# Early-fusion block: the routed tokens' low halves subtracted on another engine, new order tables, and reordered loads

## The chip, the cores and the metric

One Trainium2 chip, one of its cores. The time is device microseconds (us) of one execution; the kernel before was timed three times, and one more execution was profiled.

## The reference, cut to what matters

64 images are cut into 196 patches each, embedded to 192 columns, and joined with 32 text tokens to 229 tokens. One attention block (six heads, rotary queries and keys, a decay mask instead of a softmax, group norm, a gate) and one mixture of experts (eight experts, two per token, and a shared one) follow.

```
h = concat([patch_embed(x), txt])                     # (64, 229, 192)
h = h + attention(layernorm(h))
xt = layernorm(h)
w, idx = gate(xt)                                     # softmax, two of four groups, two of eight experts
routed = sum over the two of  w * (swiglu((xt W1 + B1) * (xt W3 + B3)) W2 + B2)
h = h + routed + shared_ffn(xt)
```

## The kernel before, in words

The work goes by pairs of images: 32 pairs, one per **turn**. In turn p, attention runs on pair p, the embedding on pair p+1, the gate and the shared expert on pair p-1, and the routed experts on tiles of 128 tokens that earlier pairs have filled. A token's row is scattered by an indirect DMA of GpSimd into its experts' regions of a buffer in memory (`slots`); seven full tiles per turn are fetched back in two rounds, four tiles and three (`fetch.0` to `fetch.6`); their results are added into the output by indirect DMAs (`add`, L849), each of which waits until the one before has landed. What is left over after the last pair is a **flush** of 27 tiles.

Each engine has one program. Its order within a turn is written out by hand in a table: `TENSOR`, `SCALAR`, `VECTOR`, `GPSIMD`, `SYNC`. A step is a name with its indices; `.late` says that the step belongs to the turn before. Engines meet only at semaphores, so a step that waits holds up all that stands behind it in its own table. Turns 4 to 30 are a loop, the others are written out. The flush has tables of its own (`FLUSH_TENSOR` and so on).

The matmuls are made more precise by splitting an operand into a rounded high half and the rest, the low half. For a round of routed tiles: `x_in` transposes the fetched rows into the PSUM banks 2 and 3 of `psF` (L1691, L1696); `x_hi` copies them, rounded and negated, to `xtA_hi`, `xtB`, `xtZ` on ScalarE (L1004, L1006, L1007); `x_low` adds the negated high half to the same banks with two matmuls by an identity (L1554, L1556, in the helper `less_hi`); `x_lo` copies what is left to `xtA_lo` and `xtB` on ScalarE (L1026, L1028); then `up.2` to `up.5` may run (L1520 to L1524). There are two rounds per turn, of 512 and 384 columns, from turn 2 on, and seven rounds in the flush: 69 in all. `up` of a group of two tiles is followed by `half` (ScalarE, L1041), `prod` (L1433), `clip_e`, `clip_o`, `lin` (VectorE), `tanh` (ScalarE), `glu` (VectorE, L1455), `g_turn` (TensorE, L1722), `g_copy` (ScalarE, L1055), `down` (L1731), and `scaled` (ScalarE, L1062), after which the tiles' `add` may go. `fate` (VectorE, L1421 to L1425) reads the tiles' combine weights and token numbers out of the fetched rows.

Attention's part of a turn: `project` (L1500 to L1515), `change` (ScalarE, L925 and L926), `cos`, `sin` (VectorE, L1173, L1180) and `by_sin` (GpSimd, L805) for the rotation, `value` (L932), `score`, `masked` (L1187), `mix`, `head_sums`, `gate_in`, and `attn_out` (L1643). The next pair's embedding closes the turn: `embed` (L1536), `tokens`, `stats_1`, `rstd_1`, `norm_1` (L898), `turn_1`, `hi_1`, `low_1`, `lo_1` (L1012, L1014), and the next turn's `project.0`. The pair's own second norm goes `stats_2`, `rstd_2` (L821), `norm_2`, `turn_2`, `hi_2`, `low_2`, `lo_2`, and `up.0` and `up.1` of the shared expert.

Ahead of the turns the weights are loaded by SyncE in twelve pieces, pieces 0 to 3 for attention and 4 to 11 for the experts. ScalarE rounds each (`split_piece`, L865), VectorE subtracts (L1086, L1091); pieces 7 to 11 reuse the room of pieces 4 to 10, and their loads wait for VectorE (`s_wlo`). Before turn 0 TensorE waits for all constants of attention and for all twelve pieces:

```
pe.wait_ge(s_attn_const, 16 * ATTN_CONSTS)
pe.wait_ge(s_wlo, 2 * len(PIECES))
```

Of the kernel before, what the change touches and what calls it, by code (L numbers as in the profile page):

```python
# [164 lines left out]
def in_order(table):  # L165
# [32 lines left out]
    pick.38.late  pick.39.late  pick.40.late  pick.41.late  pick.42.late  cos.0  sin.0  cos.1  sin.1  pick.43.late  # L198
    cos.2  sin.2  cos.3  sin.3  cos.4  pick.0  cos.5  prod.0  sin.4  clip_e.0  sin.5  clip_o.0  cos.6  pick.1  cos.7
    sin.6  sin.7  lin.0  pick.2  cos.8  prod.1  cos.9  pick.3  glu.0  sin.8  sin.9  masked.0.0  pick.4  cos.10  # L200
    masked.0.1  pick.5  clip_o.1  cos.11  masked.1.0  pick.6  clip_e.1  pick.7  sin.10  pick.8  lin.1  pick.9
    masked.1.1  pick.11  fate.0  pick.12  glu.1  pick.13  sin.11  pick.14  pick.15  prod.2  pick.17  clip_o.2
    clip_e.2  finish.0  masked.2.0  masked.2.1  lin.2  pick.18  masked.3.0  glu.2  pick.19  prod.3  masked.3.1
    clip_e.3  finish.1  masked.4.0  pick.20  clip_o.3  pick.21  masked.4.1  lin.3  pick.22  pick.23  masked.5.0
    pick.24  pick.25  glu.3  pick.26  masked.5.1  variance.0  variance.1  pick.27  pick.28  variance.2  factors.0
    fate.1  factors.1  factors.2  prod.4  pick.29  clip_o.4  gate_mul.0  clip_e.4  lin.4  glu.4  tokens.0  gate_mul.1
    pick.30  pick.31  gate_mul.2  pick.32  tokens.1  stats_1  prod.5  pick.33  add_attn.0  pick.34  clip_e.5  pick.35
# [1654 lines left out]
```

## Time and profile before

| | us |
|---|---|
| three timed runs | 2602.42, 2603.39, 2604.65 |
| the profiled execution, its own time | 2602.28 |
| its span, first to last instruction | 2600.5 |
| TensorE busy | 2248.6 (86%) |
| VectorE busy | 1583.2 (61%) |
| ScalarE busy | 1588.0 (61%) |
| GpSimd busy | 1310.1 (50%) |

Busy times are unions of instructions over the span, so an engine with a low share may still be the one that is waited for in a stage. A matmul's row overlaps the next one's: the cost of one is the distance between starts.

### The profile page before, as it was taken

To read this page: it belongs to the slowest core of one execution; us is meant where nothing else is said; L and a number is where in the kernel's file an instruction comes from. 1 tells how busy PE (TensorE), PEld (TensorE's weight loads), DVE (VectorE), ACT (ScalarE), POOL (GpSimd) and SP (SyncE) were. 2 spreads that over 40 slices of the span, in tenths; PEclk is the share of its full clock that TensorE was granted. 3 is DMA by queue.
4 is the path that set the end of the run, shared out by engine and by line. 5 is a ranking of instruction groups with operands and counts; after the bars stand their busy time and mean duration, and the time that the engine had idled before them with its cause. 6 is when DMAs were issued, how large, how long until landed. Compare 5 with 4: busy or idle time off the path is not lost. (4 is left out here: it accounts for less than half of the span.)

```text
span 2600.5 us, 50823 instructions
## 1 busy us (share of the span) xinstructions
PE 2248.6 (86%) x12886; PEld 1962.9 (75%) x12886; DVE 1583.2 (61%) x4999; ACT 1588.0 (61%) x3904; POOL 1310.1 (50%) x1154
## 2 busy tenths in 40 slices
PE   4789999889999998999899899999999898987564
PEld 3678878778888877888788788778788777876453
DVE  4556667666667667666666666666667667664221
ACT  3446666666666666666666666666666666664232
POOL 1244555655555555665555555665555555654233
PEclk7899999999999999999999999999999999998576
DMA  6301222222212222222212222222212222211222
GB/s 168 83 29 52 56 56 50 51 59 58 56 39 51 54 54 49 52 59 58 56 37 53 55 53 50 53 59 58 56 39 51 54 54 48 53 39 41 58 47 28
DMA packets 161393, 141.44 MB, mean 54 GB/s; under 512 B 20188, under 2 KB 154525, under 8 KB 161342
## 3 DMA queue, kind: packets, MB, share of 16 engines
q1 hardware_dynamic: 113630, 89.85, 12.9%
q0 software_dynamic: 47712, 50.98, 11.3%
q8 instruction: 23, 0.38, 0.1%
q14 instruction: 28, 0.23, 0.0%
HBM read 78.56 MB, written 65.91 MB: 56 GB/s over the span
## 5 line engine op out<-in xcount | busy, mean ns | idle before, releaser
L805 POOL TENSOR_TENSOR swap<-swap,rot_tab 128x458 f32<-128x458 f32 x384 | 452.3, 1223 | 209.5 <-ACT swap L926 202.8
L838 POOL DMA_INDIRECT slots<-x2row,index x254 | 251.9, 992 | 602.6 <-DVE heads L1398 472.5
L849 POOL DMA_INDIRECT out<-hb,tile_id x217 | 358.8, 1653 | 229.7 <-ACT hb L1062 102.8
L1173 DVE TENSOR_TENSOR qk<-psA,rot_tab 128x458 f32<-128x458 f32 x384 | 242.7, 632 | 215.3 <-ACT swap L926 208.5
L1180 DVE TENSOR_TENSOR qk<-qk,swap 128x458 f32<-128x458 f32 x384 | 274.7, 729 | 63.3 <-POOL swap L805 62.0
L925 ACT ACTIVATE swap<-psA 64x458 f32<-64x458 f32 x384 | 211.7, 551 | 127.5 <-DVE qk L1180 104.6
L1536 PE MATMUL psF<-w_tok,patch 128*128 128x192 f32 (+1 forms) x1536 | 258.9, 329 | 4.6 <-DMA patch<-in_patches 4.6
L1536 PEld LDWEIGHTS psF<-w_tok,patch 128*128 128x128 f32 (+1 forms) x1536 | 253.6, 179 | 5.5 <-DMA patch<-in_patches 5.3
L1731 PE MATMUL psF<-w,gT 97*128 (+1 forms) x744 | 182.6, 367 | 84.8 <-ACT gT L1055 51.0
L1041 ACT ACTIVATE hb<-psF 128x384 f32<-128x384 f32 x202 | 94.2, 466 | 230.0 <-PE psF L1524 183.2
L1604 PE MATMUL psA<-qk 128*128 128x229 f32 x768 | 220.5, 369 | 2.6 <-DVE prob L1187 2.6
L1500 PE MATMUL psA<-x1A_hi,wA_hi 128*128 128x458 f32 x480 | 198.7, 414 | 25.9 <-DMA w_o<-in_w_o 12.5
L1731 PEld LDWEIGHTS psF<-w,gT 97*128 97x128 f32 x744 | 122.8, 199 | 123.0 <-issue 115.1
L926 ACT ACTIVATE swap<-psA 64x458 f32<-64x458 f32 x384 | 209.6, 546 | 9.3
L1433 DVE TENSOR_TENSOR hb<-psF,hb 128x384 f32<-128x384 f32 x202 | 105.3, 521 | 140.5 <-ACT hb L1041 127.8
L1055 ACT ACTIVATE gT<-psF 96x256 f32<-96x256 f32 x202 | 72.4, 359 | 190.8 <-PE psF L1722 190.0
L1501 PE MATMUL psA<-x1A_hi,wA_lo 128*128 128x458 f32 x480 | 184.3, 384 | 0.0
L1503 PE MATMUL psA<-x1B,wB_hi 128*128 128x458 f32 x480 | 184.3, 384 | 0.0
L1502 PE MATMUL psA<-x1A_lo,wA_hi 128*128 128x458 f32 x480 | 183.2, 382 | 0.0
L1605 PEld LDWEIGHTS psA<-qk 128*128 128x128 f32 x768 | 145.7, 190 | 2.7
L1643 PE MATMUL psF<-w_o,qk 128*128 128x192 f32 x768 | 136.0, 336 | 9.9 <-POOL qk L817 9.9
L1621 PE MATMUL psA<-prob,val 128*64 128x229 f32 (+1 forms) x768 | 141.4, 313 | 3.6 <-ACT val L932 1.3
(250 smaller groups left out, 5984.6 us busy)
## 6 DMA issues: line engine op xcount, KB each, us to landing
patch<-in_patches SPq DMA_DIRECT2D x32, 1176.0 KB, 6.5
xt<-slots SPq DMA_DIRECT2D x244, 100.5 KB, 2.4
out<-hid SPq DMA_DIRECT2D x64, 96.0 KB
out<-hid SPq DMA_DIRECT2D x64, 75.8 KB
slots<-x2row,index POOLq DMA_INDIRECT x254, 2.5
slots<-in_c_fill SPq DMA_DIRECT2D x36, 100.5 KB, 2.5
out<-hb,tile_id POOLq DMA_INDIRECT x217, 3.6
hid<-in_txt SPq DMA_DIRECT2D x64, 24.0 KB
```

The source lines that it names most:

```text
L805: nc.gpsimd.tensor_tensor(s, s, rot_tab[:, k:k + 1, :].to_broadcast([P, 2, T]), ALU.mult).then_inc(s_sin, 1)
L838: nc.gpsimd.indirect_dma_start(slots, bass.IndirectOffsetOnAxis(ap=index[:, slot, c:c + 1], axis=0), x2row[:, c, :], None).then_inc(s_scat ...
L849: nc.gpsimd.indirect_dma_start(out_rows, bass.IndirectOffsetOnAxis(ap=tokens_of[:, j:j + 1], axis=0), hb[:, buffer_of(p, g), j % 2, :], No ...
L925: nc.scalar.activation(swap[0:64, n % 2, :], bank[64:P, 0:TT], ACT.Copy).then_inc(s_swap, 1)
L926: nc.scalar.activation(swap[64:P, n % 2, :], bank[0:64, 0:TT], ACT.Copy).then_inc(s_swap, 1)
L1173: nc.vector.tensor_tensor(qk[:, n, :].rearrange("p (b t) -> p b t", b=2), psA[:, n % 4, 0:TT].rearrange("p (b t) -> p b t", b=2), rot_tab[ ...
L1180: nc.vector.tensor_tensor(qk[:, n, :], qk[:, n, :], swap[:, n % 2, :], ALU.add).then_inc(s_rot, 1)
L1500: nc.tensor.matmul(out, wA_hi[:, w], x1A_hi[:, :], start=True, stop=False)
L1501: nc.tensor.matmul(out, wA_lo[:, w], x1A_hi[:, :], start=False, stop=False)
L1536: last = nc.tensor.matmul(psF[0:m, 2 + b, k * D:(k + 1) * D], patch[:, 2 * c + b, t0:t0 + m], w_tok[:, c, :], start=(c == 0), stop=(c == P ...
L1604: nc.tensor.matmul(psA[:, b, 0:T], k[:, t0:t0 + P], q[:, t0:t0 + T], start=True, stop=True)
L1731: last = nc.tensor.matmul(psF[:, 3, k * D:(k + 1) * D], gT[:, half_of(p, i), k * P:(k + 1) * P], w_2[:, w], start=True, stop=True)
```

## The change

`x_low` goes, with its semaphore. `x_lo` moves from ScalarE to VectorE, where one instruction takes the PSUM bank and the rounded copy and writes minus the first minus the second, in two parts (128 partitions, then 64), each behind `x_hi`'s copies. All five order tables are new. In the preamble the loads of pieces 2 to 6 are put right behind the first patches' load and ahead of the constants, pieces 7 to 11 behind the constants of attention; ScalarE rounds pieces 7 to 9 ahead of the first pair's normalisation; TensorE waits for four pieces before turn 0 in place of twelve (it waits for all before turn 1, as before). In the flush `fate` of the first round no longer waits for the last turn's `scaled` and `add`: the flush's weights have a room of their own.

```diff
 TENSOR = in_order("""
-    project.0  project.1  turn_2.late  project.2  project.3  low_2.late  project.4  project.5  up.0  project.6
-    project.7  up.1  project.8  project.9  project.10  project.11  project.12  project.13  score.0.0  g_turn.0
-    score.0.1  score.1.0  x_in.0  score.1.1  project.14  x_low.0  score.2.0  project.15  up.2  mix.0.0  g_turn.1
-    score.2.1  mix.0.1  down.0  up.3  score.3.0  score.3.1  mix.1.0  down.1  g_turn.2  score.4.0  mix.1.1  pos
-    score.4.1  score.5.0  down.2  score.5.1  gate_in.0  g_turn.3  mix.2.0  mix.2.1  x_in.1  gate_in.1  head_sums
-    x_low.1  gate_in.2  up.4  embed.0  embed.1  g_turn.4  up.5  attn_out.0  attn_out.1  down.3  turn_1  down.4
-    g_turn.5  low_1  down.5
+    project.0  project.1  project.2  project.3  turn_2.late  project.4  project.5  project.6  project.7  low_2.late
+    project.8  project.9  up.0  project.10  up.1  project.11  project.12  score.0.0  project.13  score.0.1  project.14
+    g_turn.0  score.1.0  x_in.0  project.15  score.1.1  score.2.0  mix.0.0  up.2  score.2.1  down.0  mix.0.1
+    score.3.0  up.3  g_turn.1  score.3.1  score.4.0  down.1  mix.1.0  g_turn.2  score.4.1  mix.1.1  pos  score.5.0
+    down.2  score.5.1  mix.2.0  gate_in.0  mix.2.1  g_turn.3  gate_in.1  x_in.1  gate_in.2  head_sums  embed.0  up.4
+    embed.1  up.5  down.3  attn_out.0  attn_out.1  g_turn.4  turn_1  g_turn.5  down.4  low_1  down.5
 """)
 SCALAR = in_order("""
-    lo_1.late  norm_2.late  change.0  scaled.5.late  change.1  hi_2.late  change.2  change.3  lo_2.late  change.4
...
-    value.1  change.10  g_copy.0  change.11  x_hi.0  x_lo.0  tanh.1  value.2  value.3  half.2  g_copy.1  retained.0
+    change.0  change.1  norm_2.late  change.2  change.3  hi_2.late  change.4  change.5  lo_2.late  change.6  change.7
+    half.0  logits.0  change.8  change.9  logits.1  value.0  half.1  change.10  exp  value.1  tanh.0  change.11
+    value.2  g_copy.0  x_hi.0  value.3  half.2  tanh.1  g_copy.1  half.3  tanh.2  retained.0  g_copy.2  scaled.2
...
 VECTOR = in_order("""
...
+    pick.8  sin.10  pick.9  masked.1.0  pick.11  x_lo.0  pick.12  masked.1.1  masked.2.0  sin.11  clip_e.1  clip_o.1
...
+    pick.27  pick.28  x_lo.1  variance.0  variance.1  gate_mul.0  gate_mul.1  variance.2  pick.29  factors.0  pick.30
...
 GPSIMD = in_order("""
-    rstd_2.late  add.3.late  by_sin.0  by_sin.1  by_sin.2  by_sin.3  add.4.late  by_sin.4  by_sin.5  add.5.late
-    by_sin.6  by_sin.7  by_sin.8  by_sin.9  add.6.late  by_sin.10  by_sin.11  scatter.0  scatter.1  add.0  scatter.2
-    gn_rstd  add.1  scatter.3  scatter.4  gated.0  gated.1  gated.2  scatter.5  scatter.6  rstd_1  scatter.7  add.2
+    add.2.late  scatter.5.late  scatter.6.late  scatter.7.late  add.3.late  rstd_2.late  by_sin.0  by_sin.1
+    add.4.late  by_sin.2  by_sin.3  by_sin.4  by_sin.5  add.5.late  by_sin.6  by_sin.7  add.6.late  by_sin.8  by_sin.9
+    by_sin.10  by_sin.11  scatter.0  add.0  scatter.1  gn_rstd  add.1  scatter.2  scatter.3  gated.0  gated.1  gated.2
+    scatter.4  rstd_1
 """)
 SYNC = in_order("""
-    fetch.0  fetch.1  fetch.2  fetch.3  load  store.0  fetch.4  store.1  fetch.5  fetch.6  text
+    fetch.0  fetch.1  fetch.2  fetch.3  store.0  load  fetch.4  fetch.5  fetch.6  store.1  text
 """)
...
-FLUSH_TENSOR = [("x_in", 0), ("x_low", 0)] + flush_order([("up", 0), ("x_in", 0), ("x_low", 0), ("g_turn", 1), ("down", 1)])
+FLUSH_TENSOR = [("x_in", 0)] + flush_order([("up", 0), ("x_in", 0), ("g_turn", 1), ("down", 1)])
...
-    ("prod", 0), ("clip_e", 0), ("clip_o", 0), ("lin", 0), ("fate", 0), ("glu", 0)])
+FLUSH_VECTOR = [("x_lo", 0), ("fate", 0)] + flush_order([
+    ("prod", 0), ("clip_e", 0), ("clip_o", 0), ("lin", 0), ("x_lo", 0), ("fate", 0), ("glu", 0)])
...
-                for i in range(2, ATTN_PIECES + FFN_STAGES):
-                    load_piece(i)
                 const(s_attn_const, gn[:, GN_IN, :], a["gn_wb"])
                 const(s_attn_const, rot_tab[:, :, :], a["c_rot"])
-                for i in range(ATTN_PIECES + FFN_STAGES, 2 * len(PIECES)):
-                    load_piece(i)
                 const(s_attn_const, mask[:, :, :], a["c_mask"])
                 const(s_attn_const, heads64[:, :], a["c_heads"])
                 const(s_attn_const, w_o[:, :, :], a["w_o"])
+                for i in range(ATTN_PIECES + FFN_STAGES, 2 * len(PIECES)):
+                    load_piece(i)
...
+                if not later(p):
+                    for i in range(2, ATTN_PIECES + FFN_STAGES):
+                        load_piece(i)
...
+            for i in range(ATTN_PIECES + FFN_STAGES, ATTN_PIECES + 2 * FFN_STAGES):
+                split_piece(i)
...
-                    if not turn_is(p, 2):
-                        dve.wait_ge(s_scaled_y, routed(LAST if turn_is(p, FLUSH) else p - 1, GROUPS - 1))
-                        dve.wait_ge(s_add, 16 * tiles_done(LAST if turn_is(p, FLUSH) else p - 1, TILES - 1))
+                    if not turn_is(p, 2) and not turn_is(p, FLUSH):
+                        dve.wait_ge(s_scaled_y, routed(p - 1, GROUPS - 1))
+                        dve.wait_ge(s_add, 16 * tiles_done(p - 1, TILES - 1))
...
+            def lo_half(out, bank, hi):
+
+                return nc.vector.scalar_tensor_tensor(out, bank, -1.0, hi.bitcast(F32), ALU.mult, ALU.subtract)
+
+            def x_lo(p, a):
+                n = len(round_tiles(p, a)) * P
+                done = 3 * (rounds_done(p, a) - 1)
+                dve.wait_ge(s_xhi, done + 1)
+                lo_half(xtA_lo[:, 0:n], psF[:, 2, 0:n], xtA_hi[:, 0:n]).then_inc(s_xlo, 1)
+                dve.wait_ge(s_xhi, done + 3)
+                lo_half(xtB[DB:P, 0:n], psF[0:DB, 3, 0:n], xtB[0:DB, 0:n]).then_inc(s_xlo, 1)
...
-                pe.wait_ge(s_wlo, 2 * len(PIECES))
+                pe.wait_ge(s_wlo, ATTN_PIECES)
...
-            def x_low(p, a):
-                n = len(round_tiles(p, a)) * P
-                less_hi(psF[:, 2, 0:n], psF[:, 3, 0:n], xtA_hi[:, 0:n], xtZ[:, 0:n], slice(DB, P), s_xhi,
-                        3 * (rounds_done(p, a) - 1), 3, s_xlow)
```

The new tables also move other steps: on VectorE `stats_2` goes from the end of a turn to the start of the next (`stats_2.late`), picks 38 to 41 go the other way; on ScalarE `copy` moves from ahead of `g_copy.3` to behind `half.4`, `scaled.5` and `lo_1` to the end of their own turn.

## Rows read from the trace of the kernel before

**Rows 1.** The page: busy time (share of the span) xinstructions of each engine.

```profile
PE 2248.6 (86%) x12886; PEld 1962.9 (75%) x12886; DVE 1583.2 (61%) x4999; ACT 1588.0 (61%) x3904; POOL 1310.1 (50%) x1154
```

**Rows 2.** Turns 2 to 30: us, busy PE PEld DVE ACT POOL, clock, DMA, GB/s.

```profile
193.40:2312.40 2119.00, 1940.95 (x11484) 1707.64 (x11484) 1390.08 (x4438) 1392.75 (x3450) 1146.17 (x1011) 0.99 0.23 52
```

**Rows 3.** Waits of TensorE, 52 to 2312 us: total, times, longest.

```profile
PE psF L1731 <- DVE hid L1239: 24.6, 29, 0.8
...
PE psF L1691 <- ACT gT L1055: 20.1, 31, 0.7
...
PE psA L1500 <- DMA w_o<-in_w_o: 12.5, 1, 12.5
...
PE psF L1556 <- ACT x L1007: 0.6, 2, 0.3
```

**Rows 4.** Timeline of TensorE in one turn: start, us, line, operation.

```profile
1097.01 0.39 PE L1554 MATMUL psF<-x,ident 128*128 128x512 f32 x1
...
1097.47 0.55 PE L1604 MATMUL psA<-qk 128*128 128x229 f32 x2
...
1118.29 0.42 PE L1554 MATMUL psF<-x,ident 128*128 128x384 f32 x1
...
1119.05 0.38 PE L1500 MATMUL psA<-x1A_hi,wA_hi 128*128 128x458 f32 x1
```

**Rows 5.** Single lines' instructions: ns shortest/median/longest, first and last start; one group's mean.

```profile
L1214 DVE SCALAR_TENSOR_TENSOR qk<-qk,psA x96: 611/622/633, 100.4 to 2374.0; 128x458 f32<-128x458 f32 x96
...
L1026 ACT ACTIVATE x<-psF x69: 491/597/598, 220.9 to 2560.9; 128x512 fp32r<-128x512 f32 x37, 128x384 fp32r<-128x384 f32 x32
...
L932 ACT ACTIVATE val<-psA 128x384 f32<-128x384 f32 x128 | 58.9, 485 | 34.1 <-PE psA L1515 34.1
```

**Rows 6.** Timeline of the preamble.

```profile
18.79 0.36 DVE L1098 TENSOR_TENSOR embed<-embed,hid 128x192 f32<-128x192 f32 x1 [8.67 <-DMA swap<-in_c_ident]
...
20.82 1.16 ACT L865 ACTIVATE wA_hi<-qk 128x1152 fp32r<-128x1152 f32 x1 [12.07 <-DMA qk<-in_w_stack]
...
32.10 0.16 DVE L1153 TENSOR_TENSOR rstd<-mv,rstd 128x4 f32<-128x4 f32 x1
...
33.77 1.86 ACT L898 ACTIVATE normed<-hid,mv,rstd 128x192 f32<-128x192 f32 x4 [5.60 <-POOL mv L799]
...
39.79 0.55 ACT L1014 ACTIVATE x1B<-psA 64x458 fp32r<-64x458 f32 x1 [0.15 <-PE psA L1556]
...
52.21 0.75 PE L1500 MATMUL psA<-x1A_hi,wA_hi 128*128 128x458 f32 x1 [12.46 <-DMA w_o<-in_w_o]
```

**Rows 7.** SyncE's queue (timeline): piece 10 and the second pair's patches; then their first matmul.

```profile
42.40 0.33 SPq L669 DMA_DIRECT2D qk<-in_w_stack  x1
...
89.67 0.62 SPq L727 DMA_DIRECT2D patch<-in_patches  x1
...
96.24 9.61 PE L1536 MATMUL psF<-w_tok,patch 128*128 128x192 f32 x48 [2.02 <-DMA patch<-in_patches]
```

**Rows 8.** Timeline from the last turn into the flush.

```profile
2458.45 0.49 ACT L1041 ACTIVATE hb<-psF 128x384 f32<-128x384 f32 x1 [3.86 <-PE psF L1524]
...
2465.57 0.19 DVE L1421 TENSOR_TENSOR place<-xt,qk 128x32 f32<-128x32 f32 x1 [20.19 <-DMA out<-hb,tile_id]
...
2465.90 0.55 DVE L1433 TENSOR_TENSOR hb<-psF,hb 128x384 f32<-128x384 f32 x1
...
2461.89 1.54 POOL L849 DMA_INDIRECT out<-hb,tile_id  x1 [2.77 <-issue]
2480.81 1.54 POOL L849 DMA_INDIRECT out<-hb,qk  x1 [17.38 <-ACT hb L1062]
...
2593.97 1.54 POOL L849 DMA_INDIRECT out<-hb,qk  x1 [2.73 <-issue]
```

More of the change, by code:

```diff
@@ L188 @@
+    value.2  g_copy.0  x_hi.0  value.3  half.2  tanh.1  g_copy.1  half.3  tanh.2  retained.0  g_copy.2  scaled.2
+    tanh.3  retained.1  g_copy.3  retained.2  x_hi.1  gate_tanh.0  gate_tanh.1  gate_tanh.2  scale_b.0  half.4  copy
+    scale_a.0  scale_a.1  scale_b.1  scale_a.2  scale_b.2  scaled.3  half.5  tanh.4  norm_1  tanh.5  g_copy.4  hi_1
+    g_copy.5  scaled.4  lo_1  scaled.5
 """)
@@ L197 @@
 VECTOR = in_order("""
[L198 to L207, printed above, removed]
@@ L208 @@
-    add_attn.1  clip_o.5  pick.36  lin.5  stats_2  glu.5  pick.37
+    pick.42.late  stats_2.late  pick.43.late  cos.0  cos.1  sin.0  pick.0  sin.1  cos.2  cos.3  sin.2  sin.3  cos.4
+    cos.5  sin.4  sin.5  cos.6  cos.7  prod.0  sin.6  clip_o.0  clip_e.0  sin.7  lin.0  cos.8  pick.1  cos.9  sin.8
+    sin.9  pick.2  masked.0.0  cos.10  pick.3  pick.4  pick.5  glu.0  pick.6  masked.0.1  prod.1  pick.7  cos.11
+    pick.8  sin.10  pick.9  masked.1.0  pick.11  x_lo.0  pick.12  masked.1.1  masked.2.0  sin.11  clip_e.1  clip_o.1
@@ new lines @@
+    pick.13  lin.1  pick.14  prod.2  masked.2.1  pick.15  clip_e.2  masked.3.0  glu.1  clip_o.2  pick.17  lin.2
+    finish.0  masked.3.1  fate.0  pick.18  glu.2  pick.19  finish.1  masked.4.0  prod.3  masked.4.1  clip_o.3
+    clip_e.3  pick.20  lin.3  pick.21  masked.5.0  pick.22  glu.3  pick.23  masked.5.1  pick.24  pick.25  pick.26
+    pick.27  pick.28  x_lo.1  variance.0  variance.1  gate_mul.0  gate_mul.1  variance.2  pick.29  factors.0  pick.30
+    factors.1  factors.2  prod.4  pick.31  clip_o.4  pick.32  clip_e.4  pick.33  gate_mul.2  tokens.0  tokens.1
@@ L209 @@
+    stats_1  lin.4  prod.5  clip_e.5  pick.34  add_attn.0  pick.35  pick.36  pick.37  glu.4  clip_o.5  lin.5  pick.38
+    glu.5  pick.39  pick.40  add_attn.1  pick.41  fate.1
 """)
 GPSIMD = in_order("""
-    rstd_2.late  add.3.late  by_sin.0  by_sin.1  by_sin.2  by_sin.3  add.4.late  by_sin.4  by_sin.5  add.5.late
-    by_sin.6  by_sin.7  by_sin.8  by_sin.9  add.6.late  by_sin.10  by_sin.11  scatter.0  scatter.1  add.0  scatter.2
-    gn_rstd  add.1  scatter.3  scatter.4  gated.0  gated.1  gated.2  scatter.5  scatter.6  rstd_1  scatter.7  add.2
+    add.2.late  scatter.5.late  scatter.6.late  scatter.7.late  add.3.late  rstd_2.late  by_sin.0  by_sin.1
@@ L870, in _ @@
             nc.scalar.activation(ident[:, :], swap[:, 0, 0:P], ACT.Copy).then_inc(s_ident, 1)
+            for i in range(ATTN_PIECES + FFN_STAGES, ATTN_PIECES + 2 * FFN_STAGES):
+                split_piece(i)
             def before_attention():
-                for i in range(ATTN_PIECES + FFN_STAGES, 2 * len(PIECES)):
+                for i in range(ATTN_PIECES + 2 * FFN_STAGES, 2 * len(PIECES)):
                     split_piece(i)
@@ L1067, in _ @@
                     {"hi_1": hi_1, "norm_1": norm_1, "norm_2": norm_2, "copy": copy, "change": change, "value": value, "retained": retained, "gate_tanh": gate_tanh,
-                     "scale_a": scale_a, "scale_b": scale_b, "hi_2": hi_2, "logits": logits, "exp": exp, "x_hi": x_hi, "half": half, "lo_1": lo_1, "lo_2": lo_2, "x_lo": x_lo,
+                     "scale_a": scale_a, "scale_b": scale_b, "hi_2": hi_2, "logits": logits, "exp": exp, "x_hi": x_hi, "half": half, "lo_1": lo_1, "lo_2": lo_2,
                      "tanh": tanh, "g_copy": g_copy, "scaled": scaled},
@@ L1462, in finish @@
                                         ALU.add).then_inc(s_out, 1)
+            def lo_half(out, bank, hi):
[7 more added lines that the diff above has]
+                lo_half(xtB[DB:P, 0:n], psF[0:DB, 3, 0:n], xtB[0:DB, 0:n]).then_inc(s_xlo, 1)
             program(dve, VECTOR, FLUSH_VECTOR,
-                    {"tokens": tokens, "stats_1": stats_1, "cos": cos, "sin": sin,
+                    {"x_lo": x_lo, "tokens": tokens, "stats_1": stats_1, "cos": cos, "sin": sin,
                      "masked": masked, "variance": variance,
@@ L1752, in _ @@
                      "head_sums": head_sums, "gate_in": gate_in, "attn_out": attn_out, "turn_2": turn_2,
-                     "x_in": x_in, "low_1": low_1, "low_2": low_2, "x_low": x_low, "up": up, "g_turn": g_turn, "down": down, "pos": pos},
+                     "x_in": x_in, "low_1": low_1, "low_2": low_2, "up": up, "g_turn": g_turn, "down": down, "pos": pos},
                     before_attention, before_experts, before_flush)
```

17 lines of the change are left out of this document (2 added, 15 removed).

## The prediction

> **What bounds the kernel now.** I read the page first: TensorE is busy 86% of the span, no other engine over 61% [rows 1]. That is an average, so next came the busy times by stretch. The reader is to see there that 29 of the turns take 2119.0 us, 73.07 each, at a granted clock of 0.99 of full speed, with TensorE busy 1940.95 and VectorE 1390.08, 66% [rows 2]. So four fifths of the time pass in a stage where TensorE sets the pace. Then the waits of TensorE: in a turn it stops for some tenths of a microsecond at a time (0.85 before `down.3`, 0.65 before `x_in.1`), and `x_low` hardly ever waits for its copies [rows 3]. The preamble and the flush are bounded otherwise. Before turn 0 TensorE stands idle for 12.46 us until `w_o` has landed, though what it will multiply was ready at 40.34 [rows 6]. The flush is a chain on GpSimd's queue: its 27 adds start between 2480.81 and 2593.97, (2593.97 - 2480.81) / 26 = 4.35 us apart, each behind the landing of the one before, and the end of the kernel hangs on the last [rows 8]. The end therefore comes as early as the first add does. The three parts are priced one by one; the sum is made against the profiled execution's 2602.3, which is 1.1 below the median of the timed runs.
>
> **A turn: `x_low` off TensorE.** The cost of a matmul is the distance to the next start. `x_low.0` holds the engine from 1097.01 to 1097.47 and `x_low.1` from 1118.29 to 1119.05: 0.46 + 0.76 = 1.22 us per turn [rows 4]. On ScalarE the four copies of `x_lo` go, two of 0.597 us and two of about 0.49 [rows 5]: 2.2 us, worth nothing by themselves, since ScalarE is 66% busy in a turn [rows 2]. VectorE gets four instructions. The trace has none of this form; the nearest row is the gate's, also a scalar_tensor_tensor with one operand in PSUM, 622 ns at 458 columns and 633 at most in 96 [rows 5]. Scaled by columns that is 0.70 twice and 0.52 twice, 2.4 us per turn; from below, with part of it fixed, 0.62 and 0.5, 2.2 us. I take 2.4. VectorE goes from 47.9 to 50.4 of 73 us, so it is no bound by its sum; what counts is where it stands in the queue.
>
> **A turn: the new tables.** What they give: `x_in.1` now has `gate_in.1` between itself and `g_turn.3`, and ScalarE's `copy` no longer stands ahead of `g_copy.3`, so the 20.1 / 31 = 0.65 us wait there should go; `down.3` goes ahead of `attn_out`, so its wait for the second `add_attn`, 24.6 / 29 = 0.85 us, has no cause left [rows 3]. What they take: `score.0.0` and `score.0.1` now stand directly behind `project.12` and `project.13`, while each must wait for the `value` copy that empties its bank, 0.485 us [rows 5] and two semaphores, some 0.7 us each, and the second of these copies queues on ScalarE behind `half.1`, `change.10` and `exp`. `turn_2` moves two projections back, but its norm waits longer: `stats_2` now follows `add_attn.1`, `fate.1` and two picks, and `rstd_2` stands on GpSimd behind two adds and three scatters. I count these as even: 1.5 given, 1.5 to 2 taken, with earlier rounds of `up` on the giving side. That leaves 1.2 us per turn. Bounds: everything given and nothing taken is 1.22 + 0.65 + 0.85 = 2.7, of which I keep 2.3; nothing gained at all is 0. Times 29 turns: 35 us, between 0 and 67.
>
> **The preamble.** VectorE's first use of the constants is at 18.79, and piece 2, loaded behind them, is in at 20.82 [rows 6]; now the pieces are ahead. The bytes that have to be in before VectorE has done its five subtractions and `tokens` are the same, only the last to come are now the constants in place of the pieces: VectorE then subtracts five pieces in a row and comes to `tokens` about when it did.
> The Trainium skill speaks against this step (DMA: Bandwidth & Descriptors, section Queues, rings and completion order): on each DMA engine the descriptors of one queue are consumed in ring order, so small constants put behind 2.4 MB of weights wait for all of them. The trace agrees as far as it shows it, piece 2 coming in 2.0 us after the constants that were issued ahead of it. By the rule `tokens` would be up to some 2 us later, and the sum smaller by that.
> `norm_1` starts at 33.77, 1.67 after VectorE's last statistic began [rows 6]; three roundings of 0.9 us now stand ahead of it on ScalarE, in time in which that engine sat idle (5.60 us). The chain to `lo_1` ends at 39.79 + 0.55 as before. There TensorE may start: the constants of attention, issued before piece 7 now, should be in, and four pieces are. That is 52.21 - 40.3 = 11.9 us earlier. It isn't all kept, for SyncE must still issue everything up to the second pair's patches, which TensorE waited 2.02 us for at 96.24 [rows 7]. Piece 10's load left at 42.40 when VectorE had subtracted piece 7; VectorE can now do that right behind `stats_1`, at about 32.3 + 1.1 = 33.4. From there to the patches' issue it was 89.67 - 42.40 = 47.3 us, less three constants that now go earlier, at 0.33 to 0.62 us per issue [rows 7] 1.0 to 1.9, of which I take 1.6: 79.1, or 10.6 us sooner. I take 10. Bounds: 12 if the queue runs faster with fewer things waiting, 4 if ScalarE's roundings hold up `norm_1` for late pieces and the rest is lost to a longer turn 0.
>
> **The last turn and the flush.** VectorE sits 20.19 us before the flush's first `fate`, until the last turn's adds have landed at 2465.57, and `prod` of the first group follows at 2465.90 though its input was copied by 2458.45 + 0.49 [rows 8]. Without the wait `prod` goes at 2459.0, 6.9 us earlier. What is late next is the rest of the first group, 2480.81 - 2465.90 = 14.9 us up to its add, in which stands the second round's `x_low` and its copies, some 1.5 us net. More than 18.92 - 4.35 = 14.6 us (the distance of the two adds, less the ordinary one) can't be won, as the add chain itself is next. In the last turn `fetch.4` to `fetch.6` no longer queue behind a store, and two rounds of `x_low` go, for some 3 us; against that the last three scatters stand behind `add.2` on GpSimd, and the flush's first fetch waits for them. I take 11; bounds 5 (those scatters hold the fetch by 4 to 5 us) and 14.6.
>
> **The sum.** 2602.3 - 35 - 10 - 11 = 2546.3 for the profiled execution; with the 1.1 of the median 2547.
>
> **The rivals.**
> (a) The tables give back what TensorE saved: the two scores' waits and a late `turn_2` cost the 1.22. For it: 1.4 us of new waits can be named, and those that go are guesses from a table. Against: the waits that go have rows. Time: 2603 - 21 = 2582.
> (b) The tables win on both sides, 2.3 us per turn: 2603 - 67 - 21 = 2515. For it: both named waits have rows; against: as above.
> (c) Slower. `x_lo.0` stands on VectorE between two picks, ahead of `masked.1.1`, `masked.2.0` and `sin.11`, and waits for `x_hi`'s third copy, three times 0.6 us on ScalarE behind `value.2` and `g_copy.0`. If ScalarE comes late to `x_hi.0`, the whole VectorE queue stands, then `up.2`, `score.2.1` and `mix` behind it. A late ScalarE by 0.9 us, VectorE's 0.7 and the two scores' 1.4 are 3.0 against the saving of 1.2: +1.8 per turn, 52 in all, less 21: 2634. It decides from a loss of 21 / 29 = 0.72 us per turn on. Against: `project.15`, two scores and `mix.0.0` stand between `x_in.0` and `up.2`, some 2.7 us, and VectorE has a third of its time free.
> (d) The change of the flush does nothing, as the adds would have held the first one anyway, and the preamble is held by the patches: 6 us in place of 21, 2562. Against: 14.6 us of slack in the adds' chain are in the rows.
>
> **How the numbers follow.** The forecast has 0.57, (a) 0.18, (b) 0.11, (c) 0.10, (d) 0.04. The time is the forecast's, 2547. Its own range, from the bounds of its terms without the tables' extremes, is 2530 to 2568. To leave out no more than two in ten, the range must take in (a) and (b) but not (c): with (a) at its worse bounds for preamble and flush 2588, with (b) rounded down 2512. A difference under 0.2%, 5 us, is about what this measurement can't tell from none. Slower by more than that is (c), 0.10; same is the tail between (a) and (c), 0.03; faster is the rest, 0.87.
>
> **What would show it.** A turn of 71.9 us in place of 73.07, with no L1554 or L1556 on `x`; the two scores behind `value` as new waits of TensorE, the waits before `down.3` and `x_in.1` gone. VectorE's new instruction at 0.6 to 0.7 us. TensorE's first projection near 41, the patches' issue near 79. The flush's first add some 6 us after the last turn's last one, and 27 adds 4.35 us apart as before. The prediction is wrong if a turn is longer than 73, if `x_lo` appears as what `up.2` waits for by more than half a microsecond, or if turn 0 lengthens by what the preamble gave.

## The result and the profile after

The changed kernel takes 2534.04 us (median of 4 runs, 2532.67 to 2535.39), the kernel before 2604.02 beside it: a ratio of 0.973, 95% interval 0.9716 to 0.9745. The forecast was 2547. The profiled execution has a span of 2532.8 us, 67.7 less than before's 2600.5.

Where the 67.7 went is read from the busy times by stretch: turns 0 and 1, turns 2 to 30, the rest up to the flush's first add, the flush. The columns are those of [rows 2].

```profile
47.30:183.40 136.10, 111.52 (x598) 94.91 (x598) 81.97 (x219) 71.21 (x171) 54.18 (x54) 0.93 0.27 59
183.40:2260.70 2077.30, 1941.38 (x11368) 1699.95 (x11368) 1415.18 (x4553) 1317.47 (x3335) 1134.68 (x1010) 0.98 0.24 53
2260.70:2414.30 153.60, 108.14 (x504) 89.07 (x505) 73.90 (x247) 64.54 (x162) 64.48 (x55) 0.77 0.25 49
2414.30:2532.80 118.50, 57.72 (x219) 50.87 (x217) 30.26 (x85) 30.58 (x77) 41.79 (x27) 0.69 0.27 39
```

Against before: turn 2 starts 193.40 - 183.40 = 10.0 sooner; 29 turns take 2119.0 - 2077.3 = 41.7 less, 71.63 each in place of 73.07 [rows 2]; from there to the flush's first add it is 153.6 in place of 2480.8 - 2312.4 = 168.4, 14.8 less; the flush after it gives 1.2. The granted clock of the turns is 0.98, a little lower than before. TensorE is busy as long as before, 1941.38 us in place of 1940.95, though `x_low` is gone; what a turn has less of is TensorE's idle time, (2077.30 - 1941.38) / 29 = 4.69 us in place of 6.14 [rows 2].

The waits of TensorE, 330 to 2230 us (total, times, longest), are others than in [rows 3]:

```profile
PE psF L1552 <- ACT x2row L900: 32.2, 27, 1.2
PE psA L1605 <- ACT val L934: 31.5, 54, 0.7
PE psF L1732 <- ACT hb L1056: 15.1, 26, 0.6
...
PE psF L1732 <- DVE hid L1233: 5.6, 26, 0.3
```

The wait of `x_in.1` is gone and that of `down.3` is down from 0.85 to 0.2. New are those of the first two scores for `value`, 0.58 each. `turn_2` waits 32.2 / 27 = 1.19 a turn for its norm; the kernel before waited there too, 17.5 / 26 = 0.67, for `scaled`. `down.5` waits 0.58 for `scaled`. Three lines of the same view of the kernel before:

```profile
PE psF L1520 <- DVE hb L1433: 22.5, 14, 1.7
PE psF L1546 <- ACT hb L1062: 17.5, 21, 1.2
PE psF L1520 <- ACT x2B L1020: 15.5, 26, 1.5
```

Of the waits of the shared expert's `up` (L1520), 0.87 and 0.60 a turn, 9.8 / 27 = 0.36 is left after. No wait of `up` for `x_lo` appears. The new instruction on VectorE in turns 2 to 30, by shape (busy, mean ns, idle before):

```profile
L1460 DVE SCALAR_TENSOR_TENSOR x<-psF,x 64x512 fp32r<-64x512 f32 x29 | 19.8, 684 | 2.8
L1460 DVE SCALAR_TENSOR_TENSOR x<-psF,x 128x512 fp32r<-128x512 f32 x29 | 19.5, 674 | 0.0
L1460 DVE SCALAR_TENSOR_TENSOR x<-psF,x 128x384 fp32r<-128x384 f32 x29 | 16.2, 558 | 85.7 <-ACT x L1006 85.7
L1460 DVE SCALAR_TENSOR_TENSOR x<-psF,x 64x384 fp32r<-64x384 f32 x29 | 16.0, 551 | 9.0 <-ACT x L1009 9.0
```

That is 2.47 us a turn, against 2.4 forecast. VectorE stands 85.7 / 29 = 3.0 us a turn ahead of the second round, and the view of TensorE's waits names no step that waits for it.

The preamble (timeline of three engines), beside [rows 6]:

```profile
27.50 0.36 DVE L1092 TENSOR_TENSOR embed<-embed,hid 128x192 f32<-128x192 f32 x1 [16.47 <-DMA swap<-in_c_ident]
36.82 0.15 DVE L1147 TENSOR_TENSOR rstd<-mv,rstd 128x4 f32<-128x4 f32 x1
38.73 0.93 ACT L865 ACTIVATE wA_hi<-val 128x866 fp32r<-128x866 f32 x1 [1.34 <-DMA val<-in_w_stack]
40.60 1.85 ACT L900 ACTIVATE normed<-hid,mv,rstd 128x192 f32<-128x192 f32 x4
47.30 0.72 PE L1506 MATMUL psA<-x1A_hi,wA_hi 128*128 128x458 f32 x1 [0.73 <-ACT x1B L1016]
```

SyncE's queue: the issue of the last token constant in the kernel before, then after, behind the two issues ahead of it; and the second pair's patches after, beside [rows 7].

```profile
12.77 0.43 SPq L658 DMA_DIRECT2D swap<-in_c_ident  x1
...
13.10 8.95 SPq L657 DMA_DIRECT2D hid<-in_tok_b  x2
22.09 0.43 SPq L657 DMA_DIRECT2D swap<-in_c_ident  x1
...
86.00 0.62 SPq L724 DMA_DIRECT2D patch<-in_patches  x1
```

And the end, beside [rows 8]: the last turn's last add, the flush's first add, its last.

```profile
2402.99 1.55 POOL L849 DMA_INDIRECT out<-hb,tile_id  x1 [2.65 <-issue]
2414.27 1.55 POOL L849 DMA_INDIRECT out<-hb,qk  x1 [9.73 <-ACT hb L1056]
2526.51 1.54 POOL L849 DMA_INDIRECT out<-hb,qk  x1 [2.65 <-issue]
```

The gap between the two stages is 11.28 us in place of 18.92, and the flush's adds are 4.32 apart.

### The profile page after: what moved, and what is told of

It reads as the page before. It is cut to its first block and busy times, and to the rows that moved or that the text cites. A ratio compares the mean times of both kernels' runs of the same rounds, so it can differ in the third digit from the quotient of the medians.

```text
span 2532.8 us, 50493 instructions
## 1 busy us (share of the span) xinstructions
PE 2233.4 (88%) x12748; PEld 1947.5 (77%) x12748; DVE 1621.6 (64%) x5137; ACT 1500.6 (59%) x3766; POOL 1297.5 (51%) x1154
## 5 line engine op out<-in xcount | busy, mean ns | idle before, releaser
L805 POOL TENSOR_TENSOR swap<-swap,rot_tab 128x458 f32<-128x458 f32 x384 | 436.1, 1188 | 212.2 <-ACT swap L928 209.6
L1174 DVE TENSOR_TENSOR qk<-qk,swap 128x458 f32<-128x458 f32 x384 | 289.9, 775 | 0.0
L1542 PE MATMUL psF<-w_tok,patch 128*128 128x192 f32 (+1 forms) x1536 | 266.7, 331 | 5.3 <-DMA patch<-in_patches 5.2
L1506 PE MATMUL psA<-x1A_hi,wA_hi 128*128 128x458 f32 x480 | 213.9, 446 | 17.8 <-ACT x1B L1016 11.7
L1732 PE MATMUL psF<-w,gT 97*128 (+1 forms) x744 | 176.6, 359 | 54.9 <-ACT gT L1049 29.2
L1507 PE MATMUL psA<-x1A_hi,wA_lo 128*128 128x458 f32 x480 | 191.6, 399 | 0.0
L1508 PE MATMUL psA<-x1A_lo,wA_hi 128*128 128x458 f32 x480 | 189.4, 395 | 0.0
L1605 PEld LDWEIGHTS psA<-qk 128*128 128x128 f32 x768 | 120.7, 190 | 62.9 <-ACT val L934 53.2
L1056 ACT ACTIVATE hb<-psF,tile_w 128x192 f32<-128x192 f32 x217 | 80.7, 416 | 147.2 <-PE psF L1732 146.5
L1460 DVE SCALAR_TENSOR_TENSOR x<-psF,x 128x512 fp32r<-128x512 f32 (+3 forms) x138 | 85.8, 622 | 116.4 <-ACT x L1006 102.1
```

The costliest lines, as they stand in the source:

```text
L805: nc.gpsimd.tensor_tensor(s, s, rot_tab[:, k:k + 1, :].to_broadcast([P, 2, T]), ALU.mult).then_inc(s_sin, 1)
L1174: nc.vector.tensor_tensor(qk[:, n, :], qk[:, n, :], swap[:, n % 2, :], ALU.add).then_inc(s_rot, 1)
L1506: nc.tensor.matmul(out, wA_hi[:, w], x1A_hi[:, :], start=True, stop=False)
L1507: nc.tensor.matmul(out, wA_lo[:, w], x1A_hi[:, :], start=False, stop=False)
L1542: last = nc.tensor.matmul(psF[0:m, 2 + b, k * D:(k + 1) * D], patch[:, 2 * c + b, t0:t0 + m], w_tok[:, c, :], start=(c == 0), stop=(c == P ...
L1605: nc.tensor.matmul(psA[:, b, 0:T], k[:, t0:t0 + P], q[:, t0:t0 + T], start=True, stop=True)
```

## Experiments on the parts of the change

**The move alone, in the old order.** TensorE's `x_low` and ScalarE's `x_lo` leave the old tables, and VectorE's gets (parts of two lines)

```
-    masked.1.1  pick.11  fate.0  pick.12
+    x_lo.0  masked.1.1  pick.11  fate.0  pick.12
...
-    pick.26  masked.5.1  variance.0  variance.1
+    pick.26  masked.5.1  x_lo.1  variance.0  variance.1
```

> The kernel before with the low halves of the experts' tokens on VectorE and nothing else: x_low gone from TensorE, x_lo from ScalarE, x_lo.0 on VectorE after pick.9 and x_lo.1 ahead of variance.0, every other step of the tables, the preamble and the flush's wait as before. Theory 1 (the matmuls that leave TensorE are the turn's gain, and the new tables give and take evenly): a turn of 71.8 to 72.2 us in place of 73.07, 29 turns give 25 to 37, the flush 1 to 3, so 2564 to 2578. Theory 2 (the new order is the gain, the move alone only shifts work to an engine that comes late): a turn stays at 73 or grows by what VectorE's queue is held up, 2595 to 2620. If the waits before down.3 (0.85) and x_in.1 (0.65) keep their size here, they are the old tables' own.

Measured: 2615.32 us, ratio to before 1.0044 (1.0028 to 1.0061). It is slower, by 0.4%. Turns 2 to 30:

```profile
196.90:2330.80 2133.90, 1931.74 (x11369) 1685.85 (x11369) 1473.39 (x4554) 1331.35 (x3334) 1146.69 (x1011) 0.99 0.23 52
```

A turn takes 73.58, 0.51 more than before, though 1.22 us of matmuls are gone: TensorE's busy time falls by (1940.95 - 1931.74) / 29 = 0.32 only, and its idle time rises by 0.83. A new wait of TensorE stands in the view, and one round of it shows where it is from: `x_in.0`'s transposes, the three copies on ScalarE, the subtractions on VectorE, `up.2` on TensorE.

```profile
PE psF L1524 <- DVE x L1458: 19.5, 26, 0.8
```

```profile
1254.21 0.60 PE L1690 MATMUL psF<-ident,xt 128*128 128x128 f32 x4
1254.85 0.60 ACT L1004 ACTIVATE x<-psF 128x512 fp32r<-128x512 f32 x1 [0.58 <-PE psF L1690]
1255.95 0.59 ACT L1007 ACTIVATE x<-psF 64x512 fp32r<-64x512 f32 x1
1256.88 1.40 DVE L1458 SCALAR_TENSOR_TENSOR x<-psF,x 128x512 fp32r<-128x512 f32 x2
1258.55 0.44 PE L1524 MATMUL psF<-wA_hi,x 128*128 x1 [0.33 <-DVE x L1458]
```

The chain is 4.3 us long here and TensorE runs out of other work before it ends; the mean wait is 19.5 / 26 = 0.75. It accounts for 0.75 of the 1.73 that separate +0.51 from -1.22. This is a step that the prediction's rival (c) named, but (c) had VectorE stand there for ScalarE, and ahead of the first round it does not. It stands ahead of the second, 105.5 / 26 = 4.1 us a turn; whether that costs TensorE anything is not shown.

**The new order with the work left on TensorE and ScalarE.** The changed kernel with `x_low.0` behind `score.1.1`, `x_low.1` behind `head_sums`, `x_lo.0` and `x_lo.1` behind the `x_hi` of their round; new preamble and flush kept.

In the tables of VectorE, TensorE and ScalarE, for the first round (the second likewise):

```
-    pick.9  masked.1.0  pick.11  x_lo.0  pick.12  masked.1.1
+    pick.9  masked.1.0  pick.11  pick.12  masked.1.1
...
-    project.15  score.1.1  score.2.0  mix.0.0
+    project.15  score.1.1  x_low.0  score.2.0  mix.0.0
...
-    x_hi.0  value.3
+    x_hi.0  x_lo.0  value.3
```

> The changed kernel with the low halves done on TensorE and ScalarE again: x_low.0 behind score.1.1, x_low.1 behind head_sums, x_lo.0 and x_lo.1 behind the x_hi of their round, everything else of the new tables, the new preamble and the flush without its wait kept. Theory 1 (the gain of a turn is x_low's 1.2 us): a turn of 72.8 to 73.1 in place of 71.63, so 35 to 45 us above the changed kernel, 2568 to 2580. Theory 2 (the order is the gain): 71.6 to 71.9 a turn, 2534 to 2545.

Measured: 2598.6 us, 0.9986 (0.9975 to 0.9996), 64 us above the changed kernel.

```profile
184.60:2319.80 2135.20, 1956.93 (x11485) 1702.63 (x11485) 1356.20 (x4437) 1378.43 (x3451) 1132.78 (x1010) 0.99 0.23 52
```

```profile
PE psA L1624 <- ACT val L935: 25.9, 26, 1.0
```

A turn takes 73.63: 0.56 more than before, and 2.0 more than after. Three things can be named that the changed kernel does not have: the two `x_low`, 1.22; a wait of 25.9 / 26 = 1.0 at `mix.0.0`, for the copy `value.3`, which in this order stands on ScalarE behind the copies of `x_lo`; and one of 6.1 / 26 = 0.23 at `embed`, for the second round's `x_lo`. That is 2.4, more than the 2.0, and the clock makes up for it: the changed kernel begins all turns from 4 to 30 at half the clock (shown further below), this run 14 of these 27. Those 14 take 74.05 on average, 2.4 more than after, the other 13 take 73.2. So in these two runs neither the order nor the move gains alone; each loses half a microsecond a turn, and together they gain 1.44. Other places for `x_low` and `x_lo` in the new order were not tried.

**Repairing the old order.** Two more runs with the move in the old order, one with `mix.0.0` ahead of `up.2`, one with all of TensorE's steps around `x_in.0` as in the new order.

```
-    project.15  up.2  mix.0.0  g_turn.1
+    project.15  mix.0.0  up.2  g_turn.1
```

> The old order with the low halves on VectorE, and one swap more: mix.0.0 ahead of up.2 on TensorE, as the new order has it. Theory 1 (with the low halves on VectorE the chain x_in.0, three copies on ScalarE, two subtractions on VectorE, up.2 takes 4.8 us, which the old order covers with 3.9 us of other work): mix.0.0 adds 0.7 us of cover, a turn of 72.8 to 73.0 in place of 73.58, 2593 to 2600. Theory 2 (the old order loses elsewhere, up.2's wait only moves that loss): 73.4 to 73.7 a turn, 2610 to 2618.

Measured: 2605.4 us, 1.0008 (0.9994 to 1.0021); 73.15 a turn. The swap gives 0.43 of the 0.7 expected, which is the kernel before's turn again: the two runs further below that leave its turns alone have 73.17 and 73.18. `up.2`'s wait is gone, and `mix.0.0` has one for `value` of 0.58 in its place:

```profile
PE psA L1620 <- ACT val L932: 15.1, 26, 0.6
```

```
-    x_in.0  score.1.1  project.14  score.2.0  project.15  up.2  mix.0.0
+    project.14  x_in.0  project.15  score.1.1  score.2.0  mix.0.0  up.2
```

> The old order with the low halves on VectorE, and TensorE's steps around x_in.0 alone in the new order: project.14, x_in.0, project.15, score.1.1, score.2.0, mix.0.0, up.2 in place of x_in.0, score.1.1, project.14, score.2.0, project.15, up.2, mix.0.0. Theory 1 (what the move lost in the old order was up.2's wait for the low halves and, with mix.0.0 ahead, mix.0.0's for value; this order covers both): both waits under 0.2, a turn of 72.4 to 72.7, 2580 to 2592. Theory 2 (a wait for projections 14 and 15 on VectorE's cos takes their place, since they stand earlier): 73.0 to 73.4, 2598 to 2608.

Measured: 2604.86 us, 1.0003 (0.9991 to 1.0014); 73.30 a turn. The second theory: `mix.0.0` still waits 0.41, and projections 14 and 15, which stand earlier, wait for VectorE's `cos`, 51 times in place of 26. TensorE's order alone doesn't do it.

```profile
PE psA L1515 <- DVE qk L1165: 18.6, 51, 1.8
PE psA L1620 <- ACT val L932: 10.7, 26, 0.4
```

**The preamble alone.** The kernel before with pieces 2 to 6 ahead of the token constants and the rest of the new preamble.

```
-            pe.wait_ge(s_wlo, 2 * len(PIECES))
+            pe.wait_ge(s_wlo, ATTN_PIECES)
```

> The kernel before with the new preamble alone: pieces 2 to 6 issued ahead of the token constants, attention's constants ahead of the later pieces, three roundings done early on ScalarE, TensorE's first projection behind four pieces in place of all. Theory 1 (what the changed kernel won ahead of turn 2 is the preamble's): first projection near 47 in place of 52.2 and the start of turn 2 some 9 to 10 us earlier, 2593 to 2596. Theory 2 (half of it came from the new tables in turns 0 and 1): first projection near 47, turns 0 and 1 as long as before, 2597 to 2600. Theory 3 (the patches of the second pair hold turn 0, so it lengthens by what the start gave): 2601 to 2605.

Measured: 2595.99 us, 0.9979 (0.9968 to 0.9989). The first projection is at 46.53 and turn 2 starts at 190.9, 2.5 sooner than before, since turn 0 is 2.8 longer. A wait of `attn_out` in turns 0 and 1 is as large as in the kernel before:

```profile
PE psF L1646 <- POOL qk L818: 9.6, 2, 5.4
```

In the changed kernel the same wait (L1644 there) is 4.0. So part of the 10.0 ahead of turn 2 is the new order's, in turns 0 and 1, and the start of turn 2 lies between the second theory and the third. The time alone would fit the first theory's 2593 to 2596, but its interval leaves 3 to 8 us of gain open; the trace decides.

**The constants ahead of the pieces again**, in the changed kernel.

```
+                for i in range(2, ATTN_PIECES + FFN_STAGES):
+                    load_piece(i)
                 const(s_attn_const, gn[:, GN_IN, :], a["gn_wb"])
...
-                if not later(p):
-                    for i in range(2, ATTN_PIECES + FFN_STAGES):
-                        load_piece(i)
```

> The changed kernel with one thing put back: pieces 2 to 6 are issued behind the six token constants, as before; the rest of the new preamble is kept. Theory 1 (the constants' landing at 27.5 us in place of 18.8 is what held the first projection at 47.3, where the prediction had 40.3): tokens near 29 in place of 34, the first projection at 41 to 43, and 4 to 6 of that kept, 2528 to 2530. Theory 2 (the pieces then come late to VectorE, or the second pair's patches hold turn 0, so nothing is kept): first projection at 45 to 48 or turn 0 longer by as much, 2533 to 2536.

Measured: 2531.12 us, 0.9728 (0.9706 to 0.9751). That is 2.9 below the changed kernel's median, which the times can't tell from nothing; the rows can.

```profile
28.84 0.35 DVE L1133 TENSOR_TENSOR hid<-psF,embed 128x192 f32<-128x192 f32 x1
34.25 0.92 ACT L864 ACTIVATE wB_hi<-qk 128x866 fp32r<-128x866 f32 x1 [6.46 <-DMA qk<-in_w_stack]
37.20 1.84 ACT L899 ACTIVATE normed<-hid,mv,rstd 128x192 f32<-128x192 f32 x4
43.90 0.72 PE L1505 MATMUL psA<-x1A_hi,wA_hi 128*128 128x458 f32 x1 [0.73 <-ACT x1B L1015]
```

`tokens` is back at 28.84, 5.1 sooner than in the changed kernel, but `norm_1` and the first projection are only 3.4 sooner, the latter at 43.90 in place of the 41 to 43 expected. Turn 2 starts at 178.5, 4.9 sooner. What holds `norm_1` now is on ScalarE: the roundings of pieces 7 to 9 stand ahead of it, and the first waits until 34.25 for its piece. The first theory is right on the constants, and 1.7 of the 5.1 is lost to the roundings.

**The flush's wait alone**, in the kernel before.

```
-                    if not turn_is(p, 2):
+                    if not turn_is(p, 2) and not turn_is(p, FLUSH):
```

> The kernel before with one edit: the flush's first fate no longer waits for the last turn's scaled rows and adds. Theory 1 (the wait is on the path, as the predicted 6.9 us had it): the flush's first add 6 to 8 us earlier, 27 adds 4.35 apart as before, 2595 to 2598. Theory 2 (the first group is held by something else, its fetches or the adds before it): first add within 1 us of where it was, 2602 to 2604.

Measured: 2591.51 us, 0.9957 (0.9942 to 0.9972), 10 us less than before.

```profile
2464.39 1.54 POOL L849 DMA_INDIRECT out<-hb,tile_id  x1 [2.76 <-issue]
2473.35 1.54 POOL L849 DMA_INDIRECT out<-hb,qk  x1 [7.41 <-ACT hb L1062]
```

The gap between the adds is 8.96 in place of 18.92: the wait was on the path, and worth more than the 6.9 forecast.

## Experiments on what is left in a turn

**The scores one projection later**, in the changed kernel.

```
-    project.12  score.0.0  project.13  score.0.1  project.14
+    project.12  project.13  score.0.0  project.14  score.0.1
```

> The changed kernel with the first two scores moved one projection back on TensorE (project.12, project.13, score.0.0, project.14, score.0.1, g_turn.0), so that the copies of value that they wait for, 0.58 us each, have a projection's time more. Theory 1 (these waits are on the path of a turn): 1.0 to 1.2 less per turn, 70.5, 2500 to 2506. Theory 2 (VectorE's masked.0.0 and what follows come later with the scores, and the time comes back as a wait before mix or up.2): within 0.3 of 71.63 a turn, 2525 to 2540.

Measured: 2537.49 us, 0.9748 (0.9721 to 0.9774): no gain. The scores' waits have left the list, and a projection ahead of them waits for VectorE instead, 36.0 / 28 = 1.3 a turn:

```profile
PE psA L1517 <- DVE qk L1167: 36.0, 28, 1.3
```

**`turn_2` one projection later.**

```
-    project.3  turn_2.late  project.4
+    project.3  project.4  turn_2.late
```

> The changed kernel with turn_2 one projection later on TensorE (project.4 ahead of turn_2). Theory 1 (its wait of 1.18 for the norm is on the path of a turn): 0.9 to 1.1 less per turn, 2503 to 2510. Theory 2 (the next projections are held by ScalarE's copies and VectorE's cos at the same time as before, as the run with the scores one projection later showed for project.14, so the wait only turns up again further on): 71.4 to 71.7 a turn, 2527 to 2536.

Measured: 2535.59 us, 0.9732 (0.9716 to 0.9749), a turn of 71.63 as before the edit. The wait for the norm is gone but for 0.5 us in all, and a projection waits 30.4 / 27 = 1.13 a turn in its place:

```profile
PE psA L1506 <- DVE qk L1167: 30.4, 27, 1.4
```

The two runs moved the two largest waits of TensorE, and the turn stayed at 71.53 and 71.63. The new waits are those of projections for VectorE's `cos`, so the time won was waited for a few steps on.

**Matmuls that compute nothing.** In the changed kernel nearly every turn takes 71.6 to 71.7, and starts at half the clock. One of them, for the 3.4 us from just ahead of `project.0`, in the same columns as [rows 2]:

```profile
1185.40:1188.80 3.40, 3.24 (x9) 2.87 (x10) 0.00 (x0) 1.35 (x4) 2.88 (x3) 0.51 0.38 59
```

In all 27 turns from 4 to 30 the granted clock of this stretch is 0.50 to 0.53, which is 1.2 GHz; in the kernel before it is 1.00 in 12 of these turns and 0.50 to 0.67 in 15. The scores' run above shows what that costs in the new order, within one kernel: four of its turns begin at 1.00 and take 70.8, the other 23 take 71.7. One whole turn of each kind:

```profile
470.80:541.60 70.80, 65.52 (x393) 57.60 (x393) 48.72 (x157) 45.50 (x116) 39.29 (x35) 1.00 0.24 54
541.60:613.20 71.60, 66.80 (x393) 58.66 (x393) 48.17 (x157) 45.42 (x116) 39.49 (x35) 0.98 0.24 54
```

In the kernel before no such difference shows: its 12 turns that begin at 1.00 take 73.2 on average, the other 15 take 73.1. What TensorE does just before (changed kernel, timeline, idle time in brackets):

```profile
1180.85 1.02 PE L1552 MATMUL psA<-ident,normed 128*128 128x128 f32 x8 [0.38 <-ACT normed L900]
1182.19 0.91 PE L1732 MATMUL psF<-w,gT 97*128 x4 [0.21 <-DVE hid L1233]
1183.63 0.42 PE L1562 MATMUL psA<-x1B_z,ident 128*64 128x458 f32 x1 [0.31 <-ACT x1Z_b L894]
1184.63 0.59 PE L1732 MATMUL psF<-w,gT 97*128 x2 [0.58 <-ACT hb L1056]
1185.56 0.75 PE L1506 MATMUL psA<-x1A_hi,wA_hi 128*128 128x458 f32 x1 [0.34 <-ACT x1B L1016]
```

The edit puts matmuls into these pauses; they add work and leave the result alone. One more stands inside `low_1`.

```
+            def spin(p, n, k):
+                for _ in range(0 if isinstance(p, int) else n):
+                    nc.tensor.matmul(psA[:, 0, 0:TT], wA_hi[:, 0:P], wA_hi[:, 0:TT], start=True, stop=True)
...
-    g_turn.4  turn_1  g_turn.5  down.4  low_1  down.5
+    g_turn.4  spin.1.0  turn_1  g_turn.5  down.4  low_1  spin.2.1  down.5  spin.1.2
```

> The changed kernel with five matmuls per turn that compute nothing (128x458, into a bank that no one reads), put where TensorE stands still at the end of a turn: one ahead of turn_1, one inside low_1, two ahead of down.5, one ahead of project.0. Theory 1 (TensorE's pauses ahead of project.0 are why its clock is granted at 0.5 for 3.4 us at the start of nearly every turn, which costs 1.6 us): the half-clock stretch gone from most turns, a turn of 70.0 to 70.4, 2490 to 2500. Theory 2 (the stretch has another cause, or it comes at another place): stretches as before, a turn as long or up to 0.5 longer by the matmuls that don't fit into the pauses, 2534 to 2550.

Measured: 2508.02 us, 0.9635 (0.9609 to 0.9661), 26 us below the changed kernel. The same stretch in one of its turns, and turns 2 to 30:

```profile
1175.50:1178.90 3.40, 3.28 (x16) 2.94 (x16) 0.55 (x1) 2.26 (x6) 3.02 (x5) 1.00 0.36 58
...
183.10:2236.50 2053.40, 1931.82 (x11504) 1690.29 (x11504) 1430.11 (x4553) 1316.04 (x3335) 1131.57 (x1010) 1.00 0.24 54
```

Sixteen matmuls in place of nine, at 1.00, in 26 of the 27 turns; a turn of 70.81. The one turn at 0.51 is turn 4, and the turn ahead of it is written out and gets none of the five (`isinstance(p, int)`). So the pauses at a turn's end were what let the clock fall, as the first theory has it; which of them would have to be filled was not tried. The gain is 0.82 a turn, half of the 1.6 expected and nearly all of the 0.9 by which the scores' run shows the two kinds of turn apart. `turn_2`'s wait grows from 1.19 to 36.8 / 27 = 1.36, and projections wait for `cos` for another 10.2 / 26 = 0.39.

```profile
PE psF L1553 <- ACT x2row L901: 36.8, 27, 1.5
PE psA L1507 <- DVE qk L1168: 10.2, 26, 1.0
```

The Trainium skill (TensorE: Matmul & The Clock Gate, section A second HAM failure mode: psum-queue depth-cycling) reports of another kernel that frequent short idles between groups of matmuls were enough to let the clock swing between its two levels. The trace agrees: none of the pauses above is longer than 0.58 us.

**What helped, together.** Constants first and the five matmuls; then `turn_2` one projection later as well.

> The changed kernel with both edits that helped: pieces 2 to 6 behind the token constants, and the five matmuls that compute nothing at the end of a turn. If the two gains are independent, 3 + 26 below the changed kernel: 2502 to 2507; if the preamble's gain is lost to turn 0 once the clock differs, 2506 to 2510.

Measured: 2504.84 us, 0.9616 (0.96 to 0.9632), the fastest version of this study with the next: 29 us below the changed kernel, as 2.9 and 26 would add up to.

> As the run before it, with turn_2 one projection later too. If turn_2's wait of 1.2 to 1.4 is on the path, 2472 to 2480; if it turns up again further on, 2498 to 2508.

Measured: 2505.11 us, 0.9618 (0.9602 to 0.9634): at full clock, too, `turn_2`'s wait only turns up again, as one of projections for VectorE's `cos`, 36.7 / 28 = 1.3 a turn.

## Why the prediction was right, and where it was not

**A turn.** The forecast was 1.2 a turn, and 1.44 was measured; the waits at `x_in.1`, `down.3`, the two scores and `turn_2` moved the way the prediction said. But the 1.2 was put together wrongly. Two steps failed. ScalarE's copies of `x_lo` were "worth nothing by themselves", because ScalarE is 66% busy in a turn [rows 2]; in the new order they cost 1.0 a turn at `mix.0.0` and 0.23 at `embed`, in the places that the run with the work left there gave them. And the tables were counted as even, while the new order with `x_low` still in it costs 0.56. The sum that the runs give is +0.56 - 2.0 = -1.44, against 0 - 1.22: two errors of opposite sign, 0.56 and 0.8, leave a small one, and that is luck. What the sum could not show at all is that the parts need each other: in the old order the move loses 0.51, so to price the move by the matmuls that it removes was right only in the order that it came with. Of the old order's loss 0.75 is `up.2`'s wait for VectorE. Nearly all of the other 1.0 is in busy time, which fell by 0.32 in place of 1.22, so by that column the matmuls that stay take some 0.9 longer; why has not been settled, and the two repairs gave back no more than 0.43.

The saving was also not where the prediction had it. TensorE's busy time did not fall by 1.22 a turn, it did not fall at all; the 1.44 is idle time. The new order saves waits that the sum did not price, those of the shared expert's `up` above all, and a part of what `x_low` left free is filled by matmuls at half the clock: by the 27 stretches of 3.4 us read above, (1 - granted clock) x 3.4 is 1.7 us a turn after and 0.8 before, an estimate of the time lost.

One reading of the rows was off: `x_low` was said hardly ever to wait. In the second round its two matmuls, of 384 columns, start 0.53 apart, in the first, of 512 columns, 0.23. So some 0.3 of the 1.22 looks like a wait, most of which the busy time of the first of the two covers.

**The preamble.** Ten were forecast and ten came ahead of turn 2, by another way; that number is luck. The step that failed is that VectorE "comes to `tokens` about when it did". It counted bytes; what counted was when SyncE issued the constants, since a step of VectorE that needs them stands ahead of its five subtractions. The last of them was issued at 22.09 in place of 12.77: the seven loads put ahead of it took SyncE 7.1 us, the two of `in_tok_b` took 8.95 in place of 4.28, and those of `in_txt` 2.5 less than before. VectorE could use the constants at 27.50 in place of 18.79, and its last statistic is at 36.82 in place of 32.10, 4.7 late. The Trainium skill's rule that was weighed there (DMA: Bandwidth & Descriptors, section Queues, rings and completion order), that a DMA engine takes one queue's descriptors in ring order, had spoken for late constants. They were late, by more than the 2 us weighed there, but not behind the issue, where that rule applies: from the issue to the first use it was 27.50 - 22.09 = 5.4 us, no longer than the 6.0 before. Why the issues of `in_tok_b` took twice as long is not shown. A second term failed too: the three roundings were to fit into ScalarE's idle time, but the pieces that they wait for landed late, so `norm_1` came 40.60 - 36.82 - 1.67 = 2.1 later still. Together that is 6.8 of the 7.0 between the first projection's 47.30 and the 40.3 forecast. The bound that made the 11.9 a 10 failed as well: the patches were issued at 86.00, 3.7 sooner and not 10.6. The gain of the new preamble is thus 4.9 at the first projection, and the other 5.1 came from shorter turns 0 and 1, where the new order shortens `attn_out`'s wait from 9.6 to 4.0. The run of the preamble alone, 2.5 at the start of turn 2, and the one with the constants first bear this out.

**The end.** The forecast was 11, 14.8 was measured: 7.6 in the gap between the adds, and (2461.89 - 2312.40) - (2402.99 - 2260.70) = 7.2 in the last turn, for which some 3 were allowed. The wait taken away was undersized, 10.0 alone in place of 6.9. With the rest of the change only 7.6 remain of it.

**The rivals.** That the tables give back the saving (a) would have needed a turn of 73.07; that they win on both sides (b), one of 70.8. The slower one (c) named a step, `up.2` behind `x_lo.0`, that did cost 0.75 a turn in the old order; in the new one no wait of `up.2` for it is left, with `mix.0.0` and two scores in between. The change of the flush doing nothing (d) is refuted by the run of it alone. The range's upper end was added up wrongly: (a) with the worse bounds of the other two terms, 4 and 5, is 2603 - 9 = 2594, not 2588.

## What to carry to other kernels

Price a move between engines together with the order that it comes with: here each half alone was slower, and only a run of each half shows it. A wait on the busiest engine is not yet a gain: move the waiting step and see whether the wait goes or turns up a few steps on. Idle share says nothing about an engine that stands in a chain. What is put behind weights in a load queue is issued late, even if it is small: look at the queue's own issue times.
